# Two transformer layers on one core: modulation read by chunks, gates as columns, projection weights loaded earlier, a norm begun inside attention, one-pass bias products

## The chip, the cores and the metric

The kernel runs on one core of a Trainium2 chip. Times are device microseconds (us) of one execution. The engines are TensorE (PE, its weight loads apart as PEld), VectorE (DVE), ScalarE (ACT), GpSimd (POOL) and SyncE (SP), which here only issues transfers. PEclk is the TensorE clock granted, as a share of full speed.

## The reference, cut to what matters

Two layers over x of 2 x 512 rows of 512. `mod` has six rows per batch: shift, scale and gate for attention, then for the feed-forward part.

```python
mod = (_silu(L0_c) @ L0_wmod).reshape(L0_c.shape[0], 6, 1, -1)
ga = (2 * (ga >= 0) - 1) * jnp.maximum(jnp.abs(ga), 0.25)      # gb alike
h = _layernorm(x, axis=-1) * (1 + ca) + sa
x = x + ga * _L0_attn_ref(h, ...)      # 32 heads of 128, 8 key heads, rotary, causal
h = _layernorm(x, axis=-1) * (1 + cb) + sb
x = x + gb * _L0_ffn_ref(h, ...)       # router: 2 of 16 experts, and a shared part
    # expert: h = silu(xt @ w1 + b1) * (xt @ w2 + b2);  y + gate * (h @ w3 + b3)
    # shared: silu(xt @ sw1 + sb1) * (xt @ sw2 + sb2) @ sw3 + sb3
# layer 1: the same frame round an attention of 32 heads of 16 and a layer of LoRA experts
```

## The kernel before, in words

Every engine has a stream written out by hand, in blocks that follow each other: at the end of a block all engines meet. Waits are on semaphores. Products are either plain fp32 (two PE instructions each) or, where both sides were split into a high and a low fp32r part, `three_passes` (L99 to L101) of one instruction each.

The blocks, with their time in the profile:

- **Start, 0 to 41 us.** SP loads c, x and the six 512x512 pieces of the modulation weights. `Modulation.pe_rows` multiplies in two sets: pieces 0 and 1 (shift and scale of attention), then 2 to 5. It waits for every chunk of its set (`w_in`, one semaphore per piece) before the first product. `dve_gates` (L188) makes the gates as rows (64 x 512, then 2 x 512) and one DMA stores them to `gate0`. `Norm` makes the statistics, PE turns the normalised rows, ACT applies scale and shift, ACT and DVE split into high and low.
- **Attention 0, 41 to 867 us.** 16 steps (8 key heads by 2 batches) of 4 units (128 queries each). PE's order is `attention_order`; the other engines follow it with fixed lags (`late`). In a unit: scores S for 4 heads, DVE's mask and maximum (L797), ACT's exponential (L738), DVE's inverse (L807), ACT's scaling (L746), PE's transposes (L673), a split (ACT L753, DVE L813), the product with v, another split (ACT L760, DVE L819) and the product OUT with `a_wo`, which DVE adds into `y` (L830).
- **Norm 1, 867 to 904.8 us.** SP loads the gate rows and x. DVE multiplies y by the gate (`dve_gate`, L248), adds x (`dve_sum`, L258), counts (L261) and normalises (L281), first the 4 tiles of batch 0, then those of batch 1. PE turns (L350), ACT applies (L320), PE multiplies with the router's weights (L874).
- **Experts 0, 904.8 to 1142 us.** Routing on DVE; the shared part on PE (L1134), where each of 8 tiles begins with the bias product `gates_t` by `b3_rows` (L1163, 18 rows, plain fp32) ahead of L1166. POOL sends the rows to their experts. Then a loop of 32 groups of 128 rows: PE turns x (L1174), multiplies `owners` by `own_rows` (the experts' first biases, L1184, 16 rows, plain fp32), the rows by `w12` (L1187), turns the hidden rows (L1196), and multiplies by `w3` (L1202). After the loop, the tail: modulation for layer 1 (L157, L169), POOL gathers 16 blocks of rows back (L1119), DVE adds them weighted (L1322), makes the gates (L191 to L196), and gates, sums and normalises batch 0.
- **Projections 1, from 1142 us.** SP loads 8 weight chunks; ACT makes the high parts first of h (L358), then of the weights (L1380), POOL the low parts (L1386). DVE makes the low part of h, adds x and y for batch 1 (`dve_sum`), counts, normalises, and takes the products of PE out (L1533); PE's fifth tile waits for that.

## Time and profile before

| what | us |
| --- | --- |
| median of 3 runs | 1536.19 (1532.34 to 1536.63) |
| the profiled execution, its own time | 1531.75 |
| its span in the trace | 1530.0 |
| PE busy | 1347.6 (88%) |
| PEld busy | 1004.6 (66%) |
| DVE busy | 882.0 (58%) |
| ACT busy | 794.4 (52%) |
| POOL busy | 493.3 (32%) |
| DMA moved | 100.18 MB |

A busy share is an average over stages. PE is busy nearly without a break in attention and in the experts' loop, and stands still between the blocks; what ends its waits there is read stage by stage.

### The profile page before, as it was taken

What the parts mean: (1) busy time and instruction counts of PE and PEld (TensorE: products, weight loads), DVE (VectorE), ACT (ScalarE), POOL (GpSimd) and SP (SyncE); (2) the same over time, 40 slices, a digit from 0 to 9 for tenths busy, and PEclk for the clock granted to TensorE, in tenths of its full rate; (3) what the DMA queues carried; (4) which work ended last, traced back from release to release, by engine and by line L of the source; (5) the groups of instructions that cost most, each with busy time, mean ns of one, the idle gap of its engine ahead of it and who ended that gap; (6) DMA issues with size and microseconds to landing.
All of it is one profiled execution on the core that took longest, in us unless ns stands there. A gap on an engine that the chain in (4) does not pass through costs nothing. (4 is left out here: it accounts for less than half of the span.)

```text
span 1530.0 us, 22452 instructions
## 1 busy us (share of the span) xinstructions
PE 1347.6 (88%) x7500; PEld 1004.6 (66%) x7500; DVE 882.0 (58%) x2375; ACT 794.4 (52%) x1796; POOL 493.3 (32%) x483
## 2 busy tenths in 40 slices
PE   4799999999999998999998489999919979998888
PEld 2678778877788777887876364566517734443676
DVE  5666666666666666666664453011186376675564
ACT  3476766766767667676665231222214157666431
POOL 1552432533424425243240004111248212212450
PEclk9899999999999999999998769999959999999999
DMA  7110100100101001014200265354341000000301
GB/s 261 56 55 15 42 22 1 52 26 15 49 1 49 28 8 55 1 42 151 90 1 1 106 257 232 131 186 151 126 135 51 14 8 9 1 1 2 131 14 42
DMA packets 53620, 100.18 MB, mean 65 GB/s; under 512 B 7390, under 2 KB 15854, under 8 KB 53508
## 3 DMA queue, kind: packets, MB, share of 16 engines
q1 hardware_dynamic: 47667, 81.91, 15.9%
q0 software_dynamic: 5120, 16.78, 3.0%
q8 instruction: 62, 1.02, 0.3%
q14 instruction: 51, 0.41, 0.1%
q10 hardware_dynamic: 720, 0.06, 0.0%
HBM read 75.64 MB, written 23.09 MB: 65 GB/s over the span
## 5 line engine op out<-in xcount | busy, mean ns | idle before, releaser
L598 POOL TENSOR_TENSOR a_turned<-a_by_cos,a_by_sin 128x512 f32<-128x512 f32 x80 | 103.0, 1287 | 406.8 <-DVE a_by_sin L780 406.8
L738 ACT ACTIVATE a_probs<-a_probs,a_negmax 128x128 f32<-128x128 f32 (+3 forms) x256 | 143.1, 559 | 126.3 <-DVE a_negmax L797 125.1
L797 DVE CUSTOM_DVE_ANT_0 a_probs<-banks,shade 128x128 f32<-128x128 f32 (+3 forms) x256 | 124.5, 486 | 72.9 <-PE banks L101 69.4
L1766 DVE CUSTOM_DVE_ANT_0 banks<-banks,shade 128x128 f32<-128x128 f32 (+3 forms) x256 | 117.2, 526 | 58.4 <-PE banks L1640 58.4
L746 ACT ACTIVATE a_probs<-a_probs,a_rsum 128x128 f32<-128x128 f32 (+3 forms) x256 | 140.8, 550 | 0.0
L813 DVE TENSOR_TENSOR a_pt_lo<-banks,a_pt_hi 128x512 fp32r<-128x512 f32 x160 | 105.3, 682 | 35.4 <-ACT a_pt_hi L753 34.7
L99 PE MATMUL banks<-a_wo_hi,a_o_hi 128*128 128x512 f32 x256 | 107.7, 421 | 15.0 <-issue 15.0
L780 DVE TENSOR_TENSOR a_by_sin<-a_plain,a_table 64x512 f32<-64x512 f32 x160 | 119.2, 745 | 2.2
L604 POOL TENSOR_TENSOR a_qk_lo<-a_turned,a_qk_hi 128x512 fp32r<-128x512 f32 x80 | 105.5, 1322 | 25.1 <-ACT a_qk_hi L723 25.1
L807 DVE RECIPROCAL a_rsum<-a_rowsum 128x1 f32<-128x1 f32 x256 | 42.0, 164 | 121.3 <-ACT a_probs L738 118.1
L1711 ACT ACTIVATE a_probs<-banks 128x512 f32<-128x512 f32 (+1 forms) x192 | 83.9, 537 | 48.3 <-PE banks L1651 48.2
L673 PE MATMUL banks<-ident,a_probs 128*128 128x128 f32 x640 | 91.3, 278 | 14.9 <-ACT a_probs L746 14.9
L99 PE MATMUL banks<-h_hi_attention,a_wq_hi 128*128 128x512 f32 x256 | 102.1, 399 | 0.0
L101 PE MATMUL banks<-a_wo_hi,a_o_lo 128*128 128x512 f32 x256 | 101.5, 397 | 0.0
L100 PE MATMUL banks<-a_wo_lo,a_o_hi 128*128 128x512 f32 x256 | 101.5, 397 | 0.0
L100 PE MATMUL banks<-h_lo_attention,a_wq_hi 128*128 128x512 f32 x256 | 100.9, 394 | 0.0
L101 PE MATMUL banks<-h_hi_attention,a_wq_lo 128*128 128x512 f32 x256 | 100.8, 394 | 0.0
L1800 POOL TENSOR_SCALAR_AFFINE_SELECT a_probs<-a_probs 128x512 f32<-128x512 f32 x64 | 39.8, 634 | 175.1 <-ACT a_probs L1711 175.1
L753 ACT ACTIVATE a_pt_hi<-banks 128x512 fp32r<-128x512 f32 x160 | 88.8, 581 | 9.9 <-PE banks L673 9.9
L673 PEld LDWEIGHTS banks<-ident,a_probs 128*128 128x128 f32 x640 | 74.3, 142 | 25.7 <-ACT a_probs L746 18.8
L778 DVE TENSOR_TENSOR a_by_cos<-a_plain,a_table 128x512 f32<-128x512 f32 x80 | 67.2, 840 | 37.0 <-ACT a_plain L714 31.2
L99 PE MATMUL banks<-a_pt_hi,a_v_hi 128*128 128x512 f32 x160 | 67.7, 423 | 19.5 <-DVE a_pt_lo L813 19.4
(324 smaller groups left out, 3353.9 us busy)
## 6 DMA issues: line engine op xcount, KB each, us to landing
a_raw<-in_chunks SPq DMA_DIRECT2D x72, 256.0 KB, 2.6
rows_in<-a_nought SPq DMA_DIRECT2D x64, 128.0 KB, 1.8
w<-in_w SPq DMA_DIRECT2D x16, 512.0 KB, 8.9
xs<-rows_in SPq DMA_DIRECT2D x32, 256.0 KB, 2.6
rows_out<-e_prod POOLq DMA_DIRECT2D x32, 256.0 KB, 2.6
wmod_first<-in_wmod SPq DMA_DIRECT2D x24, 256.0 KB, 8.8
k<-in_l_chunks SPq DMA_DIRECT2D x20, 256.0 KB, 5.1
w<-in_w SPq DMA_DIRECT2D x16, 256.0 KB, 9.2
```

The costliest lines, as they stand in the source:

```text
L99: pe.matmul(out, lh, rh, start=start, stop=False)
L100: pe.matmul(out, lh, rl, start=False, stop=False)
L101: return pe.matmul(out, ll, rh, start=False, stop=stop)
L598: pool.tensor_tensor(turned[:, n % 2, :], by_cos[:, :], by_sin[:, :], ALU.add).then_inc(s_["roped"], 1)
L604: pool.tensor_tensor(qk[1][:, s % 2, x, :], turned[:, n % 2, :], qk[0][:, s % 2, x, :].bitcast(F32), ALU.subtract).then_inc(s_["qk_done"], 1)
L673: mm = pe.transpose(turn_banks[n % 2][:, h * P:(h + 1) * P], probs[:, unit_of(s, u) % 2, h, j * P:(j + 1) * P], g.ident[:, :])
L738: act.activation(p_, p_, ACT.Exp, scale=-1.0, bias=negmax[:, n % ring:n % ring + 1], accum_out=rowsum[:, n % ring:n % ring + 1]).then_inc( ...
L746: act.activation(p_, p_, ACT.Copy, scale=rsum[:, n % ring:n % ring + 1]).then_inc(s_["normed"], 1)
L780: last = dve.tensor_tensor(by_sin[z:z + half, :], plain[a:a + half, n % 2, :], table[a:a + half, 1, :], ALU.mult)
L797: dve.tensor_tensor_reduce(out=probs[:, unit % 2, h, 0:w], in0=score_banks[n % 3][:, 0:w], in1=g.shade[:, TT * P - w:], scale=-1.0, scalar ...
L813: dve.tensor_tensor(pt[1][:, n % 2, :], turn_banks[n % 2][:, :], pt[0][:, n % 2, :].bitcast(F32), ALU.subtract).then_inc(s_["pt_done"], 1)
L1766: dve.tensor_tensor_reduce(out=unmasked, in0=unmasked, in1=g.shade[:, TT * P - w:], scale=-1.0, scalar=-NEG, op0=ALU.add, op1=ALU.min, acc ...
```

## The change

**Modulation.** Loads go chunk by chunk over all pieces of a set, with one semaphore per set and chunk; `pe_rows` waits before each chunk's products. The second set's rows are all turned into columns, and the gates are made on those (128 x 16) and stored by four DMAs whose contiguous run is one element:

```diff
         for k in range(KT):
+            pe.wait_ge(self.w_in[which][k], 16 * len(self.SETS[which]))
             for at, n in enumerate(self.SETS[which]):
...
-    def dve_gates(self, dve, gate):
+    def dve_gates(self, dve):
+        dve.wait_ge(self.cols, 2)
+        link(dve.tensor_copy(gate, self.columns(0)[:, :, :, 0:B]))
+        link(dve.tensor_scalar(sign, gate, 0.0, 2.0, ALU.is_ge, ALU.mult))
+        link(dve.scalar_tensor_tensor(out=gate, in0=gate, scalar=-1.0, in1=gate, op0=ALU.mult, op1=ALU.max))
+        link(dve.tensor_scalar(gate, gate, 0.25, None, ALU.max))
+        link(dve.scalar_tensor_tensor(out=gate, in0=sign, scalar=-1.0, in1=gate, op0=ALU.add, op1=ALU.mult))
+    def store_gates(self, queue, dram):
+        queue.wait_ge(self.chain, 9)
         for n in range(2):
+            for b in range(B):
+                queue.dma_start(dram[b, n, :].rearrange("(j p) -> p j", p=P), self.gate[:, n, :, b],
+                                allow_slow_non_contiguous=True).then_inc(self.g.stored, 16)
```

**Start.** ACT applies batch 0 before it takes the root of batch 1 and makes the high parts of the first weights between the two batches; DVE begins the modulation rows before it counts batch 1.

**Norm 1 in attention.** x, its buffers and the gate rows live through attention; SP loads gate rows and x once the last projection is done. In the last step (step 15) DVE takes gate, sum and count of tiles 0 to 5 from a list, two after each maximum of units 2 and 3 and the rest at once after the sum of unit 1, then the variance; the normalisation of batch 0 stands near its end, and ACT's root behind its last work:

```diff
+            for t in range(TT + 2):
+                ready += [(part, t - n) for n, part in enumerate((gate_rows, add_rows, count_rows)) if 0 <= t - n < TT]
             for _, part, op in late(ops, lags):
...
+                if part == "max" and op[2] >= 2:
+                    for _ in range(min(2, len(ready))):
+                        piece, t = ready.popleft()
+                        piece(t)
+                if part == "add" and op[2] < 2:
+                    ready += [(piece, TT + op[2]) for piece in (gate_rows, add_rows, count_rows)]
+                if part == "add" and op[2] == 1:
+                    while ready:
+                        piece, t = ready.popleft()
+                        piece(t)
+                    norm.dve_variance(dve, link, 0)
+                if part == "out" and op[2] == TT - 1:
+                    norm.dve_normal(dve, link, 0)
```

DVE, unit 2 of the last step, before (L797 the maximum with its read, L807 the inverse, L813 the split of the turned probabilities, L830 the sum into y):

```order
L797 ISA a_probs,a_negmax<-banks,shade 128x384
L797 ISA a_negmax 128x1
L807 RECIPROCAL a_rsum<-a_rowsum 128x1
L813 TENSOR_TENSOR a_pt_lo<-banks,a_pt_hi 128x512 x2
L797 ISA a_probs,a_negmax<-banks,shade 128x384
L797 ISA a_negmax 128x1
L807 RECIPROCAL a_rsum<-a_rowsum 128x1
```

The same place of DVE after (L816, L826, L832 are those lines now; L259 is the gate product, L269 the sum with x, L272 the count):

```order
L816 ISA a_probs,a_negmax<-banks,shade 128x384
L816 ISA a_negmax 128x1
L269 TENSOR_TENSOR x<-x,y 128x512
L259 TENSOR_TENSOR y<-y,gate 128x512
L826 RECIPROCAL a_rsum<-a_rowsum 128x1
L832 TENSOR_TENSOR a_pt_lo<-banks,a_pt_hi 128x512 x2
L816 ISA a_probs,a_negmax<-banks,shade 128x384
L816 ISA a_negmax 128x1
L269 TENSOR_TENSOR x<-x,y 128x512
L272 BN_STATS n_stats<-x 128x6
L826 RECIPROCAL a_rsum<-a_rowsum 128x1
```

Two pieces stand between each maximum and the next inverse. Later in the step, before the split that the last unit's product waits for, DVE had this:

```order
L807 RECIPROCAL a_rsum<-a_rowsum 128x1
L830 TENSOR_TENSOR y<-banks,y 128x512
L813 TENSOR_TENSOR a_pt_lo<-banks,a_pt_hi 128x512
L797 ISA a_probs,a_negmax<-banks,shade 128x512
L797 ISA a_negmax 128x1
```

and has this (L277 and L280 are the variance):

```order
L826 RECIPROCAL a_rsum<-a_rowsum 128x1
L849 TENSOR_TENSOR y<-banks,y 128x512
L272 BN_STATS n_stats<-x 128x6
L259 TENSOR_TENSOR y<-y,gate 128x512
L269 TENSOR_TENSOR x<-x,y 128x512
L272 BN_STATS n_stats<-x 128x6
L277 BN_AGGR n_mv<-n_stats 128x2 x4
L280 TENSOR_SCALAR n_var<-n_mv 128x4
L832 TENSOR_TENSOR a_pt_lo<-banks,a_pt_hi 128x512
L816 ISA a_probs,a_negmax<-banks,shade 128x512
L816 ISA a_negmax 128x1
```

Four pieces and the variance have come between the sum into y and that split. The norm block keeps gate, sum and count of tiles 6 and 7, variance and normalisation of batch 1, and all of PE's and ACT's work but batch 0's root.

**One-pass biases.** `own_rows` and `owners` have 48 rows in fp32r (rows 0 to 15 the high part, 32 to 47 the rest), `gates_t` and `b3_rows` 96 rows in three groups of 32, so that one pass gives the product of the split operands. The same `pe.matmul` calls stay. POOL makes the splits of the biases while it waits for the routing; the router writes the gates three times over (L972 of after), and DVE copies the turned gates to fp32r and subtracts:

```diff
-        own_rows = sb("own_rows", [E0, 2 * INTER])
-        owners = sb("owners", [E0, 2, GROUP])
+        own_rows = sb("own_rows", [OWN_ROWS, 2 * INTER], F32R)
+        owners = sb("owners", [OWN_ROWS, 2, GROUP], F32R)
...
-        b3_rows = sb("b3", [EX, D])
+        b3_rows = sb("b3", [3 * GATE_ROWS, D], F32R)
...
+                dve.tensor_tensor(gates_t[gate_lows, cols], g.bank[5 + n][gate_lows, :], gates_t[gate_lows, cols].bitcast(F32),
+                                  ALU.subtract).then_inc(s_["turned_sb"], 1)
```

**Tail and projections.** `w3` now lies in the buffer k1, which outlives the experts, and the projection weights are loaded into it behind the last product with `w3`; the gate rows for the tail are loaded after the last x was turned instead of before the loop. In the projections ACT alternates between h and the weights, and PE waits chunk by chunk:

```diff
-            sync.wait_ge(mod.chain, 7)
-            sync.dma_start(gate1_dram, g.gate1).then_inc(g.stored, 16)
+            sync.wait_ge(s_["x_turned"], STEPS0)
+            norm.gate.load(sync)
+            sync.wait_ge(s_["y_mm"], STEPS0)
+            for n in range(2 * KT):
+                sync.dma_start(w3[:, n, :], next_weights[n]).then_inc(g.p1_in[n], 16)
+            mod.store_gates(sync, gate1_dram)
...
             def high_passes(n):
                 for k in range(KT):
+                    pe.wait_ge(norm.split_lo, k + 1)
                     pe.wait_ge(chunks.hi_done, k + 1)
...
             for k in range(KT):
                 norm.act_hi(act, k)
-            chunks.act(act, range(2 * KT))
+                chunks.act(act, (k,))
+            chunks.act(act, range(KT, 2 * KT))
```

ACT at the start of the projections, before (L358 makes the high part of h, L1380 that of the weights, L314 is the root of batch 1, L1502 the cosine product, L320 applies scale and shift):

```order
L358 ACTIVATE h_hi_attention<-y 128x512 x4
L1380 ACTIVATE p_w_hi<-k 128x512 x8
L314 ACTIVATE n_std<-n_var 128x4
L1502 ACTIVATE y<-banks,p_trig 128x512 x5
L320 ACTIVATE v<-banks,mod 128x512 x2
```

and after (L369, L1468, L325 are the first three of those lines now):

```order
L369 ACTIVATE h_hi_attention<-y 128x512
L1468 ACTIVATE p_w_hi<-k 128x512
L369 ACTIVATE h_hi_attention<-y 128x512
L1468 ACTIVATE p_w_hi<-k 128x512
L369 ACTIVATE h_hi_attention<-y 128x512
L1468 ACTIVATE p_w_hi<-k 128x512
L369 ACTIVATE h_hi_attention<-y 128x512
L1468 ACTIVATE p_w_hi<-k 128x512 x5
L325 ACTIVATE n_std<-n_var 128x4
```

The last high part of h stands behind three of the weights.

## Rows read from the trace of the kernel before

**Rows 1.** Stages: us, busy time of each engine, PEclk, DMA share, GB/s.
```profile
867.00:904.80 37.80, 19.01 (x96) 18.25 (x97) 21.08 (x52) 7.95 (x12) 0.00 (x0) 0.55 0.67 259
964.40:1101.40 137.00, 134.93 (x544) 84.27 (x544) 18.59 (x64) 39.90 (x96) 25.05 (x61) 1.00 0.46 157
```

**Rows 2.** Timeline, PE in the experts' loop: start, us, line, operation.
```profile
1091.28 0.69 PE L1184 MATMUL banks<-e_own_rows,e_owners 16*128 16x256 f32 x2
1091.91 1.99 PE L1187 MATMUL banks<-w,gate 128*128 x8
```

**Rows 3.** Timeline, PE in the shared part, one tile.
```profile
957.77 1.12 PE L1163 MATMUL banks<-e_b,gate 18*128 18x512 f32 x2
958.82 1.98 PE L1166 MATMUL banks<-own_w,e_prod 128*128 128x512 f32 x4
```

**Rows 4.** Timeline, PE in attention: single passes, the first behind four transposes.
```profile
844.44 0.47 PE L99 MATMUL banks<-a_qk_hi 128*128 128x512 f32 x1
844.75 0.39 PE L100 MATMUL banks<-a_qk_lo,a_qk_hi 128*128 128x512 f32 x1
844.98 0.40 PE L101 MATMUL banks<-a_qk_hi,a_qk_lo 128*128 128x512 f32 x1
```

**Rows 5.** Timeline, the loop: DVE's copy of the turned hidden rows and PE's product.
```profile
1094.05 0.29 DVE L1313 COPY own_w<-banks 128x128 f32<-128x128 f32 x1 [2.23 <-PE banks L1196]
1094.48 1.12 PE L1202 MATMUL banks<-w,own_w 128*128 x2
```

**Rows 6.** Last step of attention: a stretch as in rows 1, then DVE and PE.
```profile
824.80:846.60 21.80, 17.09 (x74) 13.95 (x75) 10.47 (x31) 12.71 (x29) 0.00 (x0) 0.84 0.00 0
...
845.86 0.68 DVE L813 TENSOR_TENSOR a_pt_lo<-banks,a_pt_hi 128x512 fp32r<-128x512 f32 x1
...
846.60 0.50 PE L99 MATMUL banks<-a_pt_hi,a_v_hi 128*128 128x512 f32 x1 [0.53 <-DVE a_pt_lo L813]
```

**Rows 7.** Timeline, the norm block: ACT, DVE's gate products, PE, and PE in the next block.
```profile
869.00 1.28 ACT L314 ACT_TABLE_LOAD   x1 [7.70 <-issue]
...
871.87 2.50 DVE L248 TENSOR_TENSOR h_rows<-y,rows_out 128x512 f32<-128x512 f32 x4 [6.05 <-DMA rows_out<-gate_scratch]
...
883.02 3.67 PE L350 MATMUL banks<-ident,h_rows 128*128 128x128 f32 x16 [17.94 <-DVE h_rows L281]
...
904.80 1.94 PE L1142 MATMUL banks<-ident,h 128*128 128x128 f32 x8 [0.84 <-PEq L86]
```

**Rows 8.** Timeline, the tail: POOL's gathers and DVE's sums and gates.
```profile
1109.94 0.94 POOL L1119 DMA_INDIRECT w<-rows_out,s_index  x1 [0.30 <-issue]
...
1113.51 1.54 DVE L1322 SCALAR_TENSOR_TENSOR y<-w,s_gate,y 128x512 f32<-128x512 f32 x2 [0.81 <-DMA w<-rows_out,s_index]
...
1114.96 0.41 DVE L191 TENSOR_SCALAR w<-w 64x512 f32<-64x512 f32 x1
1115.38 0.95 POOL L1119 DMA_INDIRECT w<-rows_out,s_index  x1 [0.30 <-issue]
...
1118.50 2.99 DVE L1322 SCALAR_TENSOR_TENSOR y<-w,s_gate,y 128x512 f32<-128x512 f32 x4
```

**Rows 9.** Timeline, the start: PE's rows of the second set.
```profile
30.27 5.34 PE L157 MATMUL banks<-wmod_first,m_silu_c 128*32 128x512 f32 x32 [3.34 <-DMA wmod_first<-in_wmod]
```

**Rows 10.** Timeline, the projections: DVE's sums, POOL, PE's fifth tile.
```profile
1145.30 5.74 DVE L258 TENSOR_TENSOR x<-x,y 128x512 f32<-128x512 f32 x4
...
1157.25 1.81 POOL L1424 MEMSET k<- 128x2048 f32 x1
...
1161.99 0.47 PE L99 MATMUL banks<-p_w_hi,h_hi_attention 128*128 128x512 f32 x1 [2.69 <-issue]
```

**Rows 11.** DMA queues over 867 to 870 us: packets, MB, share of 16 engines.
```profile
q10 hardware_dynamic: 102, 0.02, 3.7%
```

**Rows 12.** Timeline, attention's first new weights: POOL's low parts, PE's first use.
```profile
44.30 3.79 POOL L591 TENSOR_TENSOR a_wq_lo<-a_raw,a_wq_hi 128x512 fp32r<-128x512 f32 x3
...
49.70 0.40 PE L99 MATMUL banks<-h_hi_attention,a_wq_hi 128*128 128x512 f32 x1
```

More of the change, by code:

```diff
@@ L7 @@
+from collections import deque
 from contextlib import ExitStack
@@ L582, in _ @@
                                nought[:, :]).then_inc(g.cleared, 16)
+            sync.wait_ge(s_["split"], len(weights))
+            sync.wait_ge(s_["qk_done"], STEPS * (REP + 1))
+            sync.wait_ge(g.stored, 64)
+            norm.gate.load(sync)
+            norm.load(sync)
         @block.gpsimd
@@ L768, in _ @@
                     run[part](op)
+            norm.act_root(act, 0)
         @block.vector
@@ L1059, in _ @@
         def _(sync):
-            for dst, src in ((bias[:, :, :], biases), (own_rows[:, :], own_bias), (b3_rows[:, :], b3)):
+            for dst, src in ((bias[:, :, :], biases), (own_raw, own_bias), (b3_raw, b3)):
                 sync.dma_start(dst, src).then_inc(s_["small_in"], 16)
-            norm.gate.load(sync)
             for e in range(W12_FIRST, E0):
@@ L1415, in _ @@
         def _(sync):
-            chunks.load(sync)
             sync.dma_start(trig[:, :, :, :], rope1).then_inc(s_["trig_in"], 16)
@@ L1512, in _ @@
             norm.dve_split(dve, (0,))
-            norm.dve_sum(dve, 1)
+            norm.dve_sum(dve, range(TT, NT))
             for t in range(TT, NT):
@@ L2156, in build @@
         g.cleared, g.stored = (ctx.enter_context(nc.semaphore(n)) for n in ("cleared", "stored"))
+        g.gate1_room = sb("gate1", [P, 2, D])
+        g.gate_cols = sb("gate_cols", [P, 2, KT, B])
+        rows = sb("x", [P, NT, D])
+        g.sem = semaphores(nc, ctx)
+        g.p1_in = [g.sem(f"p1_in{n}") for n in range(2 * KT)]
+        norm1 = Norm(nc, ctx, g, "n1", 4, 3, gate=GateRows(nc, g, "rows0", a["gate0"], (0,), g.gate1_room[:, :, :].unsqueeze(1)),
+                     x_dram=a["x"], xn=g.y, hf=g.y, split=False)
+        norm2 = Norm(nc, ctx, g, "n2", 1, 0, xn=g.y, hf=g.y)
+        norm2.parts = [g.y[:, 0:KT, :], None]
         part = ctx.enter_context(ExitStack())
+        g.x = rows
         operands(part, "attention0")
@@ L2181, in _ @@
                 begun.load(sync)
-                for n in range(2, 6):
-                    for k in range(KT):
+                for k in range(KT):
+                    for n in range(2, 6):
                         mod.load(sync, n, k)
-                sync.wait_ge(mod.chain, 7)
-                sync.dma_start(a["gate0"], gate).then_inc(g.stored, 16)
+                mod.store_gates(sync, a["gate0"])
             @block.gpsimd
@@ L2252, in build @@
             sem = g.sem = semaphores(nc, ph)
-            rows0 = ph.enter_context(nc.sbuf_tensor("rows0_out", [P, 1, B, D], F32))
-            rows = GateRows(nc, g, "rows0", a["gate0"], (0,), rows0)
-            norm = Norm(nc, ph, g, "n1", 4, 3, gate=rows, x_dram=a["x"], hf=g.hf, xn=g.h_rows, split=False)
-            router.norm = norm
+            norm = router.norm = norm1
+            norm.hf = g.hf
+            norm.parts = [g.hf[:, :, b * T:(b + 1) * T] for b in range(B)]
             block = ph.enter_context(nc.Block())
@@ L2260, in _ @@
             def _(sync):
-                sync.wait_ge(g.stored, 16)
-                rows.load(sync)
-                norm.load(sync)
                 for m in range(EX - E0):
```

230 lines of the change are left out of this document (147 added, 83 removed).

## The prediction

> **What bounds the kernel now.** I read the stages first, then the timeline inside each stage that the change touches. In the experts' loop PE is busy 134.93 of 137.0 us at full clock [rows 1]: 32 groups, so 4.28 us a group, and what PE saves there the kernel saves. In the norm block PE is busy 19.01 of 37.80 us at a clock of 0.55 [rows 1], and its first transposes waited 17.94 us for DVE [rows 7]: the bound is the chain load, gate, sum, count, normalise. In the last step of attention PE has work but waits for DVE and ACT in turn; DVE is busy 10.47 of 21.80 us there [rows 6]. The tail and the start of the projections hang on DVE, and in the tail also on POOL's gathers [rows 8, 10]. The rest of attention (some 780 us) and everything from the fifth tile of the projections on keeps its instructions and should keep its time.
>
> **The change part by part.**
>
> **1. The loop's bias product.** Before, it takes from 1091.28 to 1091.91, 0.63 us [rows 2]. After, it is one pass of 256 columns. A pass of 512 columns takes 0.23 us from start to start, and 0.31 when it stands behind transposes [rows 4]: half of 0.23 is 0.12, and with the same 0.08 of changeover 0.20. I take 0.20, since here too a plain fp32 product stands ahead: 0.43 x 32 = 13.8 us, all on the path. Bounds: 0.12 gives 16.3, 0.31 gives 10.2. What could stop it is the product with w3: DVE's copy of the hidden rows ends at 1094.34 and PE starts at 1094.48 [rows 5]. But copy and turn shift together with PE, and what is shortened lies behind them.
>
> **2. The bias product of the shared part.** 957.77 to 958.82 is 1.05 us [rows 3]; one pass of 512 columns is 0.31 with the changeover [rows 4]. 0.74 x 8 = 5.9 us (6.6 without changeover). PE has no gap there. POOL's four splits of the biases lie in its wait for the routing; the larger clearing of the gates and two more writes (about 1 us) lie under PE's first shared product; DVE's two subtractions come before the third product is due. I cost these at nothing; if that cover is gone, 1 to 2 us.
>
> **3. The norm block.** In the block before, PE's transposes start at 883.02, 16.0 us after the block's start at 867.0 [rows 1, 7]. After, batch 0 is normalised already, and PE starts at once. What follows to the next block's first row at 904.80, 21.8 us [rows 7], is PE and ACT work that stays; DVE's half of batch 1 fits in beside it. ACT first issues four small router loads, and its first scaling is due a little later than today: 0.4 us. Gain 15.6 us (15 to 17; the clock may rise sooner, since PE works without a break).
>
> **4. What attention's last step pays for that.** DVE gets 18 pieces (six tiles by gate, sum, count). Four gate products take 2.50 us [rows 7], 0.62 a piece: 11.2 us, and 0.6 for the variance, 11.8. They are not behind everything: two stand behind a maximum and ahead of the next inverse. DVE's own wait there is only about 0.8 us for the exponential, so a pair of 1.25 pushes each inverse by about half a microsecond, and ACT's scaling, PE's transposes and the next scores with it. I walked the step with the durations of the trace. Unit 1's transposes come 0.6 later, unit 2's 1.6, the product OUT behind them 2.5. The heap in unit 3 is worst: four pieces and the variance, 3.2 us, between the sum into y and the split at 845.86 that PE's product at 846.60 waits for [rows 6]; that product comes at 853.2, 6.6 later, and from there the chain goes on as before, with 0.2 more. At the end ACT's root needs a table load of 1.28 us [rows 7], then DVE's small steps and four tiles, some 4.3 us against 3.5 of last product that cover them: 0.8 more. Loss 7.6 us. Bounds: nothing (DVE is idle for 11.3 of the 21.8 us [rows 6], so all might fit), and all of it, 11.8 + 0.8 = 12.6. I stay with the walk.
>
> The gate rows and x (2.5 MB) are asked for when the last projection is done, more than 15 us before DVE's first piece: hidden.
>
> **5. The start.** PE's rows of the second set ran from 30.27 for 5.34 us and had waited for their last chunk [rows 9]. After, PE could take chunks earlier, but the transposes of batch 1 stand ahead in its stream, and they now wait for a normalisation that comes behind ACT's whole work on batch 0: I get them done at 28.5 and the rows at 33.9, 1.7 earlier. The columns cost eight transposes instead of four (0.5), the gates five small operations instead of four long ones (about 2 less on DVE), and SP issues four stores instead of one at the end of the block, 1.2 more, now behind the whole chain. Net 1.1 us gained, from 3 gained to 1.5 lost.
>
> Here a rule speaks against the change. By the trace, 102 packets of at most a few hundred bytes took 3.7% of 16 engines for 3 us [rows 11], 0.017 us each. The Trainium skill ("DMA: Bandwidth & Descriptors", Rules for kernel authors) says that a strided last dimension lowers to one descriptor per element; its Specifications add that below 512 B the engine reads, modifies and writes. No run here shows such a store. By the row's price the 2048 elements of the four stores take 128 x 0.017 = 2.2 us on each engine, and attention has 4.1 us to spare: the first new weights are split by 45.6 and used at 49.70 [rows 12]. The sum takes nothing for it.
>
> **6. The tail.** From 1114.96 DVE makes gates and columns until 1118.50 [rows 8]; after, seven small operations of 0.2, so DVE is free 2.1 earlier. But the next tile but one needs its gather: the one issued at 1109.94 had landed at 1113.51, 2.6 after its 0.94 ended; the one at 1115.38 then lands about 1118.9 [rows 8], where DVE's sum of that tile began at 1120.0. So 1.1 is gained. Against it, 2.5 MB of loads (gate rows, eight weight chunks) now go out as the last rows are stored and the first gathers start; I take 1.1 for that. Net nothing, from 1 gained to 4 lost.
>
> **7. The projections' first tiles.** The weights are there at once, so PE starts about 2 us sooner. It gives this back: PE's fifth tile waits for DVE, which took its first product out behind the whole norm of batch 1 [rows 10]. ACT's last high part of h comes 1.5 us later, so DVE's sums start at about 1146.6 instead of 1145.30. DVE and POOL hinder each other there: four sums took 5.74 us [rows 10], against 2.5 for four products in the norm block [rows 7]. POOL's clearing of k until 1159.06 holds DVE's small steps anyhow, so most of the delay is swallowed: 0.5 lost, from 1 gained to 2 lost.
>
> The Trainium skill ("SBUF — State Buffer", Who interferes with whom) calls the port that DVE and GpSimd share an exclusive lock. By a pure lock, nothing of the 1.3 us would be left, since the clearing ends when it did; without it, all would be. The sum would be 0.5 lower or 0.8 higher.
>
> **Sum.** -13.8 - 5.9 - 15.6 + 7.6 - 1.1 + 0 + 0.5 = -28.3 us. The profiled execution took 1531.75, which gives 1503.4; the median of the runs was 1536.19, which gives 1507.9. I name 1505, between the two.
>
> **The rivals.**
>
> *A. The last step hides the pieces.* DVE is idle for more than half of it [rows 6]. Then the loss of 7.6 shrinks to 0.8 and the time is about 1498. Against it: DVE's idle time is in waits of under 1 us, shorter than a pair of pieces. Chance 0.15.
>
> *B. The loop has another bound.* The reserve ahead of the product with w3 is 0.14 us [rows 5], and PE's stream must read each group's expert number before the next product. If a group falls by only 0.2 us instead of 0.43, 7.4 us are missing: about 1512. For it: the regularity of the loop. Against: ACT and POOL are busy 39.90 and 25.05 of 137.0 [rows 1]. Chance 0.12.
>
> *C. The tail collides.* The weight loads slow the last stores and the gathers by 4 us or more, and attention's end loses up to 12.6: about 1512 to 1515. Chance 0.10.
>
> *D. Slower than before.* The element stores. If one element takes 0.25 us instead of 0.017, the 128 elements of an engine take 32 us, stand ahead of attention's new weights, and PE waits 28 us at 49.70, beyond the reserve of 4.1 [rows 12]; the second set of stores, in the tail, would hold the next loads too, some 25 us more. It begins to decide at 0.15 us an element, where both waits together eat the 28.3. At 0.25 it gives about 1557. Chance 0.02.
>
> *E. The change doesn't do what it says:* the bias products still run as two passes. Then 13.8 + 5.9 are missing: 1525. The tiles are declared one-pass and the PE stream has as many products as before, which says nothing of the instructions. Chance 0.02.
>
> **How the numbers follow.** The forecast, -28 with errors of a few us in each term, has 0.59. Its own range is 1498 to 1512. A to C reach from 1495 to 1515, and the bounds of parts 1, 4 and 6 add at most a few us beyond; 1494 to 1516 leaves out D, E and the ends, together less than 2 in 10. A measurement of this kernel can tell 0.3%, 4.6 us, from no change. Only D lies above 1536 and nothing within 0.3% but a chain of bad ends: faster 0.97, same 0.01, slower 0.02.
>
> **What would show it.** A group of the loop at 3.82 us from one bias product to the next (part 1; 4.05 for B). The tiles of the shared part at 2.2 us instead of 2.96. PE's transposes within 1 us of the norm block's start, and that block at 22 us. The last step of attention 7 us longer, with DVE ahead of PE's product of unit 3; if it is under 2 us longer, A holds. The start block 1 us shorter, the tail as long as today, and PE's fifth tile in the projections 20 us after the block's start as now. It would be wrong by more than the range if PE's clock fell in the longer waits of attention's last step and stayed low through its last products, or if D held.

## The result

The changed kernel takes 1524.1 us (median of 7 runs, 1520.16 to 1530.76), the kernel before on the same chip 1534.04 us (7 runs, 1530.88 to 1538.15). The ratio is 0.9945, with a 95% interval from 0.9922 to 0.9967: some 10 us faster where 28 were forecast, and above the range of 1494 to 1516.

The profiled execution of the changed kernel took 1528.75 us, its span in the trace is 1527.0 us, and PE is busy for 1343.1 us of it. Its stages, in the form of [rows 1] (us, busy time of each engine, PEclk, DMA share, GB/s): attention up to unit 2 of its last step, the rest of that step, the norm block, the experts ahead of the loop, the loop, the tail, and the projections up to PE's first product behind the fifth tile and the transposes of batch 1.

```profile
39.88:831.65 791.77, 741.42 (x3871) 625.25 (x3871) 518.50 (x1289) 514.71 (x1226) 307.95 (x239) 0.99 0.14 40
831.65:881.22 49.57, 32.69 (x129) 24.71 (x129) 29.88 (x73) 19.39 (x40) 0.00 (x0) 0.83 0.00 1
881.22:904.97 23.75, 20.05 (x96) 19.36 (x96) 6.99 (x20) 5.99 (x9) 0.00 (x0) 0.57 0.80 302
904.97:957.86 52.89, 50.63 (x148) 25.57 (x149) 25.18 (x80) 14.95 (x24) 19.10 (x22) 0.97 0.66 238
957.86:1084.84 126.98, 125.01 (x512) 80.87 (x513) 18.59 (x64) 39.88 (x95) 25.72 (x61) 1.00 0.51 169
1084.84:1134.51 49.67, 11.80 (x77) 5.71 (x76) 27.77 (x57) 4.87 (x7) 16.73 (x17) 0.65 0.67 158
1134.51:1162.27 27.76, 22.19 (x76) 16.64 (x77) 21.10 (x31) 10.80 (x20) 24.15 (x19) 0.71 0.12 39
```

Four of these stages of the kernel before, cut at the same instructions (the norm block and the loop stand in [rows 1]):

```profile
41.08:824.82 783.74, 737.48 (x3871) 622.44 (x3871) 518.00 (x1288) 514.97 (x1226) 305.90 (x239) 0.99 0.12 37
824.82:867.10 42.28, 30.95 (x129) 23.76 (x129) 16.51 (x41) 17.47 (x38) 0.00 (x0) 0.88 0.00 1
...
1101.48:1142.20 40.72, 11.50 (x73) 5.57 (x72) 29.61 (x57) 4.87 (x7) 16.66 (x17) 0.68 0.42 126
1142.20:1166.50 24.30, 18.07 (x76) 14.19 (x77) 20.16 (x30) 10.19 (x17) 21.07 (x16) 0.83 0.40 130
```

| stage | before | after | change | forecast |
| --- | --- | --- | --- | --- |
| start | 41.08 | 39.88 | -1.2 | -1.1 |
| attention, up to its last step | 783.74 | 791.77 | **+8.0** | 0 |
| last step of attention | 42.28 | 49.57 | +7.3 | +7.6 |
| norm block | 37.70 | 23.75 | -14.0 | -15.6 |
| experts ahead of the loop | 59.70 | 52.89 | -6.8 | -5.9 |
| loop | 136.98 | 126.98 | -10.0 | -13.8 |
| tail | 40.72 | 49.67 | **+8.9** | 0 |
| projections, first tiles | 24.30 | 27.76 | +3.5 | +0.5 |
| the rest | 363.5 | 364.7 | +1.2 | 0 |

The gains are there, most of them near their size. What is missing was given back in two stages for which the sum had nothing. (The table ends at 3 us and the medians at 10, since the profiled execution of after, 1528.75, is 4.6 above its median and that of before, 1531.75, is 2.3 below its own. Single executions of a stage that share its code differ by up to 2.5 us: the norm block of the runs in experiment 6 took 21.3 us in one and 23.9 in another, at a PEclk of 0.72 and 0.50. Changes of 1 or 2 us in this table are no more certain than that.)

**Where attention lost 8 us.** SP, ACT and PE at its start, after: the element stores of the gates, the loads behind them, the first new weights, and the product of PE that waits.

```profile
36.65 2.03 SPq L207 DMA_DIRECT2D gate_scratch<-gate_cols  x4
...
39.88 15.13 SPq L591 DMA_DIRECT2D x<-in_chunks  x7
...
49.78 0.63 ACT L725 ACTIVATE a_wq_hi<-x 128x512 fp32r<-128x512 f32 x1 [8.72 <-DMA x<-in_chunks]
...
51.98 1.07 ACT L732 ACTIVATE x<-banks 128x512 f32<-128x512 f32 x2
...
52.62 0.58 PE L100 MATMUL banks<-a_wv_hi,h_hi_attention 128*128 128x256 f32 x1 [4.70 <-ACT x L732]
...
55.35 0.63 PE L100 MATMUL banks<-h_hi_attention,a_wq_hi 128*128 128x512 f32 x1
```

ACT gets the first new weights 9.9 us after the block's start. PE, busy without a break since the block's start, then waits 4.70 us; the kernel before has no such wait there [rows 12]. What PE waits for is not the new weights themselves. Its next product needs a bank of PSUM (the memory that PE's results go to), ACT empties that bank with its copy at 51.98, and in ACT's stream this copy stands behind the high parts of the new weights. After the wait PE runs its passes of 512 columns at 0.63 us instead of 0.40: the granted clock has fallen. The stretch from 50 to 60 us, after (its PEclk was 1.00 in the kernel before):

```profile
50.00:60.00 10.00, 7.07 (x25) 5.84 (x25) 5.70 (x7) 3.30 (x7) 5.91 (x5) 0.66 0.41 129
```

**Where the tail lost 9 us.** After, from PE's first product of the modulation at 1084.84:

```profile
1084.84 3.63 PE L159 MATMUL banks<-h_rows,m_silu_c 128*32 128x512 f32 x16
1084.94 5.18 SPq L1153 DMA_DIRECT2D k<-in_l_chunks  x8
...
1093.19 1.02 POOL L1199 DMA_INDIRECT w<-rows_out,s_index  x1 [6.82 <-DMA rows_out<-e_prod]
...
1103.73 2.03 SPq L207 DMA_DIRECT2D gate_scratch<-gate_cols  x4
...
1112.29 1.54 DVE L1410 SCALAR_TENSOR_TENSOR y<-w,s_gate,y 128x512 f32<-128x512 f32 x2 [6.98 <-DMA w<-rows_out,s_index]
```

Two separate losses. The first gather waits for the last stores of rows and comes 8.35 us after PE's product; before, the same distance was 4.6 (1106.09 against 1101.48). That is 3.7. Then DVE waits 6.98 us for the gathers of tile 3, where before it had none to wait for [rows 8]. The shorter gates give 1.8 back. 3.7 + 7.0 - 1.8 = 8.9. So this execution adds up; how much of the 7.0 belongs to the element stores is measured in experiments 1 and 3.

### The profile page after: what moved, and what is told of

Its sections match the earlier page's. It is cut to its first block and busy times, and to the rows that moved or that the text cites. A ratio compares the mean times of both kernels' runs of the same rounds, so it can differ in the third digit from the quotient of the medians.

```text
span 1527.0 us, 22427 instructions
## 1 busy us (share of the span) xinstructions
PE 1343.1 (88%) x7468; PEld 1009.0 (66%) x7468; DVE 881.9 (58%) x2380; ACT 793.6 (52%) x1796; POOL 499.9 (33%) x487
## 5 line engine op out<-in xcount | busy, mean ns | idle before, releaser
L616 POOL TENSOR_TENSOR gate<-a_by_cos,a_by_sin 128x512 f32<-128x512 f32 x80 | 104.6, 1308 | 405.7 <-DVE a_by_sin L799 405.7
L816 DVE CUSTOM_DVE_ANT_0 a_probs<-banks,shade 128x128 f32<-128x128 f32 (+3 forms) x256 | 124.5, 486 | 72.6 <-PE banks L102 69.6
L832 DVE TENSOR_TENSOR a_pt_lo<-banks,a_pt_hi 128x512 fp32r<-128x512 f32 x160 | 105.3, 682 | 35.8 <-ACT a_pt_hi L771 34.9
L799 DVE TENSOR_TENSOR a_by_sin<-x 64x512 f32<-64x512 f32 x160 | 120.1, 751 | 2.2
L622 POOL TENSOR_TENSOR a_qk_lo<-gate,a_qk_hi 128x512 fp32r<-128x512 f32 x80 | 105.6, 1323 | 25.1 <-ACT a_qk_hi L741 25.1
L826 DVE RECIPROCAL a_rsum<-a_rowsum 128x1 f32<-128x1 f32 x256 | 41.9, 164 | 117.7 <-ACT a_probs L756 114.5
L797 DVE TENSOR_TENSOR a_by_cos<-x 128x512 f32<-128x512 f32 x80 | 66.8, 835 | 45.4 <-ACT x L732 39.3
```

Of the source, the lines that this page charges most:

```text
L616: pool.tensor_tensor(turned[:, n % 2, :], by_cos[:, :], by_sin[:, :], ALU.add).then_inc(s_["roped"], 1)
L622: pool.tensor_tensor(qk[1][:, s % 2, x, :], turned[:, n % 2, :], qk[0][:, s % 2, x, :].bitcast(F32), ALU.subtract).then_inc(s_["qk_done"], 1)
L799: last = dve.tensor_tensor(by_sin[z:z + half, :], plain[a:a + half, n % 2, :], table[a:a + half, 1, :], ALU.mult)
L816: dve.tensor_tensor_reduce(out=probs[:, unit % 2, h, 0:w], in0=score_banks[n % 3][:, 0:w], in1=g.shade[:, TT * P - w:], scale=-1.0, scalar ...
L832: dve.tensor_tensor(pt[1][:, n % 2, :], turn_banks[n % 2][:, :], pt[0][:, n % 2, :].bitcast(F32), ALU.subtract).then_inc(s_["pt_done"], 1)
```

## The experiments

All times are medians; the kernel before measured 1532.92 beside the first four runs, 1531.69 beside the next four and 1530.73 beside the last.

### 1. The gate stores behind the loads

At the start they go out behind attention's weights and zeros, in the tail behind the loads of the projections' block (`g.late` is stored there, by the same four DMAs):

```diff
-                mod.store_gates(sync, a["gate0"])
+                g.late = (mod, a["gate0"])
...
-            mod.store_gates(sync, gate1_dram)
+            g.late = (mod, gate1_dram)
```

> The changed kernel with its gate stores (4-byte elements, 2048 in each place) moved behind the transfers they stand ahead of: at the start behind attention's weights and zeros, in the tail behind the loads of the projections. Theory 1, the stores hold what is queued behind them: attention up to its last step falls from 789 to 781 us, the tail from 49.6 to 42.6, and the time from 1524 to about 1509. Theory 2, element stores disturb the DMA engines wherever they run: less than half of it comes back, and the stores' new places (attention near 740 us, the start of the projections) show new waits. Theory 3, the losses come from the other edits (order of the start, weight loads in the tail): no change.

Measured: 1507.68 us (5 runs), ratio 0.9836 to before (0.9813 to 0.9860), 16 us below the changed kernel. ACT's first new weights in this run, whose attention begins at 36.94:

```profile
39.70 1.25 ACT L727 ACTIVATE a_wq_hi<-x 128x512 fp32r<-128x512 f32 x2 [1.59 <-DMA x<-in_chunks]
```

They come 2.8 us after the block's start instead of 9.9. Attention, up to the norm block, falls from 841.3 to 833.1 (36.94 to 870.04), the tail from 49.7 to 43.6 (1073.12 to 1116.76; DVE's wait for tile 3 from 6.98 to 0.57), and the start block ends 2.9 sooner, of which 2.0 are the issues themselves. Theory 1 holds. At the stores' new place in attention, from 735 to 745 us, PE is busy for 10.00 of 10 us at a clock of 1.00; so theory 2 falls, and 3 with it.

What the stores do to others is seen in the DMA rows. From 40 to 44 us, packets, MB and share of 16 engines, first after, then this run:

```profile
q1 hardware_dynamic: 25, 0.05, 82.7%
```

```profile
q1 hardware_dynamic: 410, 0.75, 72.5%
```

The 25 packets of 2 KB that moved behind the stores took 0.827 x 16 x 4 / 25 = 2.1 us each; the 410 of the other run took 0.11 (43 of them are under 512 B; counted without these, 0.13 at most). The engines look busy with weights and hardly move any. In the tail it is the gathers, which go by another queue (q0, POOL's). Issues with KB each and median us to landing, of after from 1103.7 to 1108, and of this run from 1090.4 to 1094.5:

```profile
gate_scratch<-gate_cols SPq DMA_DIRECT2D x4, 2.0 KB, 9.4
w<-rows_out,s_index POOLq DMA_INDIRECT x4, 11.5
```

```profile
w<-rows_out,s_index POOLq DMA_INDIRECT x3, 3.8
```

A gather that shares the engines with the elements lands 11.5 us after its issue instead of 3.8, though it stands in no queue behind them. The Trainium skill ("DMA: Bandwidth & Descriptors", Queues, rings and completion order) has each engine serve its queues by turns, packet by packet; the trace agrees in that the other queue suffers too.

### 2. The same stores added to the kernel before

```diff
+def spare_store(queue, g, dram):
+    for n in range(2):
+        cols = g.mod[:, n, :].rearrange("p (j n) -> p j n", n=B)
+        for b in range(B):
+            queue.dma_start(dram[b, n, :].rearrange("(j p) -> p j", p=P), cols[:, :, b],
+                            allow_slow_non_contiguous=True).then_inc(g.spared, 16)
```

> The kernel before, with four extra stores of 512 single elements each at both places where it stores its gates, to memory that nobody reads. Theory 1: PE's next weights come 6 to 8 us late, it waits near 50 us as in the changed kernel, attention loses 8; the block at the start is 1 us longer; in the tail the stores come only after the gathers of the first four tiles are out, so 0 to 2 us there: 1543 to 1546. Theory 3, the losses belong to other edits: 1534 to 1537.

Measured: 1544.32 us (6 runs), ratio 1.0075 (1.0058 to 1.0092), 11.4 us slower. Its first new weights:

```profile
43.58 16.32 SPq L586 DMA_DIRECT2D a_raw<-in_chunks  x7
...
54.66 0.63 ACT L715 ACTIVATE a_wq_hi<-a_raw 128x512 fp32r<-128x512 f32 x1 [9.91 <-DMA a_raw<-in_chunks]
```

They come 11.1 us after the block's start at 43.58, where the kernel before had them 2.5 after; the 8.6 of delay lies just above the 6 to 8 that was expected. The start block is 2.5 longer, attention 7.8 (833.8 against 826.0), the tail 2.8. The stores alone, with nothing else of the change, cost nearly what the changed kernel lost in attention (8.0). In the tail they cost less here because they go out later, when the gathers of the first four tiles are on their way: the loss depends on what is in flight beside them.

### 3. How the delay grows, and what one pass costs

Two measurements in one kernel (one execution, 1527.12 us): in the loop the experts' first biases are added twice, and at the start four more element stores go to memory that nobody reads.

```diff
                 pe.matmul(bank, owners[:, s % 2, :], own_rows[:, :], start=True, stop=False)
+                pe.matmul(bank, owners[:, s % 2, :], own_rows[:, :], start=False, stop=False)
...
                 mod.store_gates(sync, a["gate0"])
+                spare_store(sync, g, a["spare"])
```

> Two measurements in one kernel, in stages far apart. (a) In the loop the one-pass bias product is issued twice, so the experts' first biases count double. If one pass of 256 columns costs 0.12 us and the rest of its 0.31 is a fixed changeover, a group grows from 3.935 to 4.05 us; if the pass itself costs 0.31, to 4.25. (b) At the start the four element stores are followed by four more to memory that nobody reads. If the elements take their time one by one (0.08 us for each of an engine's 128), attention's first new weights land 8 to 11 us later still; if the delay is a fixed latency of such a store, 0.5 to 2 us later.

Measured, attention's start (the first store goes out at 35.23, the block begins at 40.66) and the loop:

```profile
35.23 2.03 SPq L207 DMA_DIRECT2D gate_scratch<-gate_cols  x4
...
57.56 1.92 ACT L733 ACTIVATE a_wq_hi<-x 128x512 fp32r<-128x512 f32 x3 [15.73 <-DMA x<-in_chunks]
```

```profile
1057.98 0.38 PE L1272 MATMUL banks<-e_own_rows,e_owners 48*128 48x256 f32 x1
1058.20 0.28 PE L1273 MATMUL banks<-e_own_rows,e_owners 48*128 48x256 f32 x1
...
1062.03 0.38 PE L1272 MATMUL banks<-e_own_rows,e_owners 48*128 48x256 f32 x1
```

The weights come 16.9 us after the block's start, after 9.9 with 2048 elements and 2.8 with none. So the delay is no fixed latency; it grows with the elements. The 7.0 us of growth are not their whole price, though, since issuing four more stores also puts the first store 5.4 us ahead of the block's start instead of 3.2 (36.65 against 39.88 in the changed kernel). Counted from the first store, the weights come 22.3 us later here and 13.1 in the changed kernel: 9.2 for 128 more elements on each engine, 0.07 us an element. (Expected were 0.08, and weights that land 8 to 11 us later; by the clock of the two traces it is 57.56 - 49.78 = 7.8.)

The tail of this run holds a warning. The same four stores go out at the same place as in the changed kernel, right behind the gates, and DVE waits 0.94 us for tile 3 instead of 6.98; the tail takes 45.3 us instead of 49.7. In the traces of experiments 4 and 5, which leave the stores there too, the wait is 6.07 and 7.51. What element stores cost beside gathers can change by 6 us from one execution to the next.

A group of the loop goes from 3.93 to 4.05: the second pass costs 0.12, so of the first one's 0.31 about 0.19 is the changeover between plain fp32 and one-pass products, about half of it on each side (0.22 from the first pass to the second, 0.20 from there to the product behind).

### 4. The weight loads out of the tail

```diff
-            sync.wait_ge(s_["y_mm"], STEPS0)
-            for n in range(2 * KT):
-                sync.dma_start(w3[:, n, :], next_weights[n]).then_inc(g.p1_in[n], 16)
...
         def _(sync):
+            chunks.load(sync)
             sync.dma_start(trig[:, :, :, :], rope1).then_inc(s_["trig_in"], 16)
```

> The changed kernel with the eight weight loads of the projections back at the projections' start. Theory, the loads hold the last stores of rows and so the first gather: first gather 4.6 us after the modulation's first product instead of 8.4, tail 3.7 us shorter; and as PE's first product then comes about 2 us later, its wait ahead of the fifth tile is under 2.7 us, its clock stays up and 3 us more come back: 1517. Rival, the gather waits for something else (the gate rows' load): tail as long as now, 1521 to 1524.

Measured: 1523.91 us (6 runs), ratio 0.9944 (0.9922 to 0.9965): the changed kernel's time. First gather, fifth tile:

```profile
1090.74 1.02 POOL L1196 DMA_INDIRECT w<-rows_out,s_index  x1 [5.83 <-DMA rows_out<-e_prod]
...
1153.62 0.77 PE L100 MATMUL banks<-p_w_hi,h_hi_attention 128*128 128x512 f32 x1 [2.53 <-issue]
```

Both halves of the theory are wrong in size. The first gather comes 7.37 us after PE's product (1083.37), only 1.0 sooner, and the tail is 1.9 shorter (47.8). By difference, most of the 3.7 belongs to the other load that had moved there, the gate rows; no run moves that one alone. And the fifth tile comes 22.5 us after the block's start (1131.17) instead of 20.5, because ACT, which takes h and weights by turns, now waits for weights with parts of h behind them. PE's wait is shorter, 2.53 us, and the clock falls all the same (that first pass takes 0.77 us, and 0.47 in [rows 10]).

### 5. The norm's pieces at other places

```diff
-                if part == "max" and op[2] >= 2:
-                    for _ in range(min(2, len(ready))):
+                if part == "turned" and (op[2], op[3]) == (1, 1):
+                    for _ in range(5):
                         piece, t = ready.popleft()
                         piece(t)
-                if part == "add" and op[2] < 2:
-                    ready += [(piece, TT + op[2]) for piece in (gate_rows, add_rows, count_rows)]
-                if part == "add" and op[2] == 1:
+                if part == "out" and op[2] == 2:
                     while ready:
```

> The changed kernel with the norm's pieces in attention's last step at other places: five behind the splits of unit 1, seven and the variance behind the split of unit 2's product, where DVE had waited 3.2 and 6.7 us; those of batch 1 all in the norm block. Theory, place and not amount is what costs (a heap ahead of the split that PE waits for, and PE's clock falling in that wait): the last step is 6 us shorter, the norm block 0 to 1 longer: 1518. Rival, DVE work costs its full length wherever it stands in this step: last step 1 to 2 us shorter at most, because fewer pieces are in it, 1522 to 1524.

Measured: 1517.65 us (6 runs), ratio 0.9897 (0.9876 to 0.9917), 6.4 below the changed kernel. DVE and PE in the last step, first after, then this run:

```profile
857.02 0.69 DVE L272 BATCH_NORM_STATS2 n_stats<-x 128x6 f32<-128x512 f32 x1
...
858.10 0.69 DVE L832 TENSOR_TENSOR a_pt_lo<-banks,a_pt_hi 128x512 fp32r<-128x512 f32 x1
...
858.84 0.79 PE L100 MATMUL banks<-a_pt_hi,a_v_hi 128*128 128x512 f32 x1 [4.13 <-DVE a_pt_lo L832]
```

```profile
852.06 0.68 DVE L832 TENSOR_TENSOR a_pt_lo<-banks,a_pt_hi 128x512 fp32r<-128x512 f32 x1
...
852.79 0.50 PE L100 MATMUL banks<-a_pt_hi,a_v_hi 128*128 128x512 f32 x1 [0.53 <-DVE a_pt_lo L832]
...
855.32 0.68 DVE L272 BATCH_NORM_STATS2 n_stats<-x 128x6 f32<-128x512 f32 x1
```

After, the heap of pieces ends in the split at 858.10 that PE has waited 4.13 us for. With the heap behind the split of the product OUT (from 855.32 on), PE's wait is 0.53, as before [rows 6]. The last step takes 42.7 us here, 49.6 after and 42.3 before; the norm block, now with all of batch 1, stays at 23.5. Twelve pieces and the variance cost 0.4 us, eighteen in the other places 7.3. The amount fell too, but the six pieces that left the step are 3.7 us of DVE's work at most, so the place decides at least half of the 6.9, and the twelve pieces that stayed, over 7 us of work, cost next to nothing.

### 6. Both moves, and what lies on top

Both moves together (diffs of 1 and 5):

> The changed kernel with both moves at once: gate stores behind the loads, and the norm's pieces spread over DVE's long waits. The losses lie in different places, so they should add: 16.4 (stores) and 6.4 (pieces) below the changed kernel's 1524.1 give 1501.3. If they shared a cause (PE's clock in attention), it would be above 1505.

Measured: 1500.97 us (5 runs), ratio 0.9805 (0.9792 to 0.9819). They add, as far as these intervals can tell: the sum of the two gains in the medians gives 1501.3, in the ratios 1499.2.

On top, the tail's loads wait for gathers:

```diff
+            sync.wait_ge(back_in[1], 32)
             norm.gate.load(sync)
             sync.wait_ge(s_["y_mm"], STEPS0)
+            sync.wait_ge(back_in[3], 32)
             for n in range(2 * KT):
```

> As the run before, and the tail's loads wait: the gate rows until the gathers of tile 1 have landed, the weights until those of tile 3. Theory, the first gather waits for the last stores of rows, which share the DMA engines with the gate rows' load and the weight loads (1.0 us of its 3.7 went with the weights alone): it comes 4.6 us after the modulation's first product again, tail 39.5 to 41 instead of 43.6, 1498. Rival, the loads then collide with the gathers of the second batch and the gate rows come late for the gate product: tail as long as before the move or longer, 1501 to 1505.

Measured: 1499.73 us (5 runs), ratio 0.9800 (0.9778 to 0.9823). In the trace the first gather is back at 5.3 us behind PE's product:

```profile
1065.25 3.63 PE L159 MATMUL banks<-h_rows,m_silu_c 128*32 128x512 f32 x16
1070.50 1.02 POOL L1201 DMA_INDIRECT w<-rows_out,s_index  x1 [3.72 <-DMA rows_out<-e_prod]
```

The tail is 41.95 us against 44.14 in the run with both moves: with experiment 4, that says the gate rows' load and the weights together held the last stores. The median moves by 1.2, which these runs can't tell from nothing.

On top of both moves instead, ACT takes h first and then the weights, as before the change:

> As the first run, and ACT makes the high parts of h first and then those of the weights, as in the kernel before; the weights are loaded early still. Theory: DVE's low parts and sums start 1.5 us earlier, PE's first product 1.5 us later, so PE's wait ahead of the fifth tile shrinks from 3.7 to under 2.7 us and its clock stays up: 2.5 to 3.5 us less, 1498. Rival, DVE's sums end when POOL lets them, and the fifth tile comes as late as now: no gain, perhaps 1 us lost, 1501 to 1502.

Measured: 1499.84 us (5 runs), ratio 0.9799 (0.9785 to 0.9812). DVE's four sums start 3.1 us after the block's start instead of 5.2 and take 5.77 us instead of 6.84 (the first of them starts 0.4 us ahead of POOL's low parts and not 1.8 behind their start); but the small steps are then held by POOL's clearing, and the fifth tile comes 19.8 us after the start against 20.5. PE had waited 3.81 us, and the clock fell here too, which ends the theory. Projections and attention together are 0.8 shorter (279.2 against 280.0), less than executions of the same code differ by: they took 282.8 in the changed kernel and 280.8 in experiment 5. No gain is shown.

All four together:

> The two moves (late stores, pieces spread), and both small ones on top: the tail's loads wait for the gathers (tail 2.2 us shorter in its run's trace) and ACT's order of before (projections and attention 0.8 shorter). Theory: they add, 1498. Rival: the weights, loaded later, arrive as ACT wants them, and the second gain goes: 1500.

Measured: 1499.35 us (5 runs), ratio 0.9800 (0.9784 to 0.9816), the fastest kernel of the study, though not told apart from the two before it. Its tail is 41.4 us; the second gain doesn't show (280.0 for projections and attention).

## Why the prediction was wrong, point by point

**What failed is one sentence of part 5: "The sum takes nothing for it."** The mechanism was named there, and again as rival D, with its place and its two stages. Two numbers under that sentence were wrong.

The first is the price. It was taken from the busy time of small packets [rows 11], 0.017 us. The elements' own busy time is even smaller than that, as the DMA row from 36 to 41 us, after, shows:

```profile
q1 hardware_dynamic: 2113, 0.01, 23.8%
```

0.238 x 16 x 5 / 2113 = 0.009 us each at most, since one of the packets is a load's. An element holds its engine for about 0.07 us (experiment 3), eight times as long. The hold shows only in what stands behind. In experiment 3 even small packets show it, once over two thousand are ahead of them; the same row of that run from 40 to 47 us:

```profile
q1 hardware_dynamic: 1227, 0.00, 125.1%
```

These take 1.251 x 16 x 7 / 1227 = 0.11 us each. So the first new weights came not 2.2 us late but 7.1 behind the block's start, with another 2 us of hold hidden ahead of it.

The second is the reserve of 4.1 us. It was read up to the first product that uses new weights, at 49.70. PE is stopped before that, through ACT. Before, ACT's copy that empties PE's first bank, and PE's product that waits for it:

```profile
46.51 0.58 ACT L714 ACTIVATE a_plain<-banks 128x512 f32<-128x512 f32 x1
...
48.27 0.28 PE L99 MATMUL banks<-a_wv_hi,h_hi_attention 128*128 128x256 f32 x1
```

The copy starts as soon as the third high part of new weights is done, and ends at 47.09: 1.2 us to spare and not 4.1. After, that third high part ends 12.2 us into the block instead of 5.5, 6.7 later, which leaves 5.5; PE's product comes 12.7 us into the block instead of 7.2, 5.5 later. Even the price of 2.2 would have cost 1 us here. The other 2.5 of the 8.0 come with slow passes: the stretch behind the wait runs at 0.66 of full clock.

In the tail the prediction had looked for a collision only between weight loads and stores. Taking the elements away gave 6.0 there (49.7 to 43.6), since the gathers run beside them; experiment 3 shows that this part can also come out near 2. These 14 us are most of the miss. Rival D's threshold (0.15) was no safe distance: it asked when the elements eat the whole gain, and they cost something as soon as the delay passed 1.2 us.

**Part 1, the loop (-13.8, measured -10.0).** The mechanism was right and the term mis-sized. The one-pass product stands here, after:

```profile
1063.47 0.38 PE L1264 MATMUL banks<-e_own_rows,e_owners 48*128 48x256 f32 x1
...
1063.78 1.99 PE L1267 MATMUL banks<-w,gate 128*128 x8
...
1067.41 0.38 PE L1264 MATMUL banks<-e_own_rows,e_owners 48*128 48x256 f32 x1
```

0.31 us instead of 0.20: the lower gain of the bounds (10.2) came true. The 0.08 of changeover came from a row in attention, where one-pass products stand behind transposes [rows 4]; between plain fp32 products it is 0.19 (experiment 3). A group takes 3.93 us, halfway between the forecast (3.82) and rival B (4.05), whose cause isn't there: PE is busy for 125.01 of the loop's 126.98 us.

**Part 2, the shared part (-5.9, measured -6.8).** A tile is 1.95 us from one bias product to the next instead of 2.96 [rows 3], so 1.01 saved and not 0.74:

```profile
940.87 0.80 PE L1243 MATMUL banks<-e_b,e_gates_t 96*128 96x512 f32 x1
...
942.82 0.79 PE L1243 MATMUL banks<-e_b,e_gates_t 96*128 96x512 f32 x1
```

8.1 in all; 0.7 is lost ahead of the first tile (it starts 35.9 us into the block instead of 35.2) and 0.6 behind the last, at the bottom end of the 1 to 2 us that stood there for a lost cover. Why a tile gains more than its bias product has no answer in these runs.

**Part 3, the norm block (-15.6, measured -14.0).** PE starts at once, as forecast:

```profile
881.26 3.48 PE L361 MATMUL banks<-ident,y 128*128 128x128 f32 x16 [2.60 <-PEq L87]
...
897.37 6.98 PE L924 MATMUL banks<-r_w,h 128*128 128x16 f32 x32 [0.96 <-ACT h L331]
```

0.9 is lost up to the router's first products, 5.57 us behind PE's transposes instead of 4.64: they wait for ACT's four loads to be issued and to land (the prediction had 0.4), and the first 32 of them then give 0.9 back. The clock did not stay up longer, as had been thought possible: the last 32 products took 6.98 us, where before they had taken 4.92. The miss of 1.6 is no more than this block's spread between executions of the same code (21.3 and 23.9 in experiment 6).

**Part 4, the last step (+7.6, measured +7.3).** The walk found the place: the heap of four pieces and the variance ahead of PE's product. That the size fits is partly luck, since two errors cancel. PE's product comes 5.4 us later against unit 2's start and not 6.6; and 1.2 follow that the walk did not have, 0.4 before and 0.8 in the twelve products of OUT, which ran longer at the low clock. At the end it is 0.6 (forecast 0.8). What the walk did not say, and experiment 5 shows, is that most of the pieces could be had for 0.4.

**Part 5, the rest of the start (-1.1, measured -1.2)** holds in its sum, and here too with luck: the items written in it (1.7 earlier, 0.5 for the columns, 2 less on DVE, 1.2 for the issues) add up to 2.0 gained and not 1.1. The four issues take 2.0 us.

**Part 6, the tail (0, measured +8.9).** Gates by columns gave 1.8 where 1.1 was forecast. The loads cost 3.7 instead of 1.1, close to what rival C has, and the gate rows among them more than the weights (experiments 4 and 6). The rest is the elements.

**Part 7, the projections (+0.5, measured +3.5).** PE's fifth tile, after, and the first product behind the transposes:

```profile
1155.04 0.77 PE L100 MATMUL banks<-p_w_hi,h_hi_attention 128*128 128x512 f32 x1 [3.50 <-issue]
...
1162.27 0.48 PE L100 MATMUL banks<-p_w_hi,h_hi_attention 128*128 128x512 f32 x1
```

The tile comes 20.5 us after the block's start instead of 19.8: +0.7, as forecast. But PE, started 2 us sooner, waits 3.50 instead of 2.69 us [rows 10], and its twelve passes and the transposes behind them take 7.2 us instead of 4.5, at the lower clock. The low clock cost 2.7 us. That the head start brought it about is not shown: in experiment 4 PE starts without it and waits only 2.53 us, and the clock falls all the same. DVE's small steps did end with POOL's clearing, as part 7 has it, but the clearing itself came 0.7 later (15.8 us into the block instead of 15.05), which is the whole 0.7; that its end would stay was assumed.

**The rivals.** A (the pieces are hidden) is false for the placement made and true for another. B is false. C's first half came nearly true (3.7 us, where it has 4 or more), its second did not. D came true in mechanism, at a price where it costs half of the gain and not all of it. E is false: the products run in one pass, and that its 1525 lies beside the measured 1524 is chance.

## What to carry to other kernels

A store whose contiguous run is one element must be priced by what it holds up, and that can't be read from the busy time of small packets: count the elements per engine, take 0.07 us each from here as a first guess, and issue it where no load or gather that somebody waits for is in flight; moving it was worth 16 us. A reserve ends at the first thing that stops the bound engine, and that can be another engine's copy that stands behind the late load, not the first use of what was loaded: walk the other engines' streams too. Work put into another engine's waits was nearly free here only where it stood behind the operation that the bound engine waits for next, so place it by the wait (3.2 and 6.7 us on DVE here), not evenly. And when a wait of PE grows, add the slow passes behind it to the price.

## What the runs showed of the hardware

- Each 4-byte element that a store scatters to memory held its engine's transfers for about 0.07 us: from the first store to the first load's data, 22.3 us with 256 elements on each engine and 13.1 with 128. Behind the block's start that shows as 2.8, 9.9 and 16.9 us for 0, 128 and 256. The trace shows 0.009 us of busy time for each of the first 2112 small packets and 0.11 for those from 40 to 47 us in experiment 3; 2 KB packets behind them took 2.1 us instead of 0.13.
- The hold reaches other queues: POOL's gathers landed after 11.5 instead of 3.8 us. How much of it DVE felt varied, with waits of 0.94, 6.07, 6.98 and 7.51 us for the same tile behind the same stores.
- A one-pass product of 256 columns between plain fp32 products costs 0.31 us, a second one right behind it 0.12.
- PE's granted clock fell to its lower level (1.2 GHz; a pass of 512 columns takes 0.63 us and not 0.40) after waits of 4.70, 4.13 and 3.50 us in the changed kernel, 2.53 in experiment 4 and 1.84 in experiment 1 (at 50.24); in the kernel before after one of 4.10 (at 827.98) and, 0.8 us behind its end, after one of 1.75 (at 849.31), but not after one of 2.69 (at 1161.99). The length of the wait alone does not tell; why is open.
